# Second attention: the values' product of a step in two halves of 256 queries, with a product for a maximum between them

### Which function is being tuned?

```
Bx, Nx, C = x.shape                      # 4, 1024, 128
hd = C // HEADS                          # 16 heads of 8
scale = hd ** (-0.5)
...
attn = jnp.einsum('bhqd,bhkd->bhqk', q, k) * scale
attn = jax.nn.softmax(attn, axis=-1)
out = jnp.einsum('bhqk,bhkd->bhqd', attn, v)
out = out.transpose(0, 2, 1, 3).reshape(Bx, Nx, C)
return out @ proj_w + proj_b
```

### Which lines change?

The values' product of each odd step (four heads, 512 queries) is issued as two products of 256 queries, half 0 ahead of the odd step's second maximum product and half 1 behind it. The key tile that starts an accumulation (`kt == 0`) stays whole, in the place of half 0. The signal that the product is done moves to the end of half 1. Nothing changes on the other engines, and the arithmetic of each output element is the same.

```diff
--- before.py
+++ after.py
@@ -1147,21 +1147,24 @@
                     last = pe.matmul(bank(first + hh), KS[rows, k0:k0 + P], QM[rows, q0:q0 + BLK], start=True, stop=True)
                 last.then_inc(M["d_fill"], 1)
 
-            def values(u, g, k, nxt):
+            def values(u, g, k, nxt, half):
 
                 qh, kt = k // BT, k % BT
-                pe.wait_ge(M["d_read"], ring(u, 2 * k + 1, nxt) + 1)
-                if k == 0:
-                    pe.wait_ge(M["d_vunit"], u + 1)
-                if kt == 0:
-                    pe.wait_ge(M["d_osb"], u * 2 + qh)
-                for j in range(G):
+                w = BLK // 2 if kt else BLK
+                if half == 0:
+                    pe.wait_ge(M["d_read"], ring(u, 2 * k + 1, nxt) + 1)
+                    if k == 0:
+                        pe.wait_ge(M["d_vunit"], u + 1)
+                    if kt == 0:
+                        pe.wait_ge(M["d_osb"], u * 2 + qh)
+                for j in range(G if kt or not half else 0):
                     s = 2 * k + j // 2
-                    last = pe.matmul(PS[32 * j:32 * j + VW, 6 * BLK:7 * BLK],
+                    p0 = (s % 4) * 2 * BLK + (j % 2) * BLK + half * w
+                    last = pe.matmul(PS[32 * j:32 * j + VW, 6 * BLK + half * w:6 * BLK + (half + 1) * w],
                                      v_unit[g % 2][:, (kt * G + j) * VW:(kt * G + j + 1) * VW],
-                                     PB[:, (s % 4) * 2 * BLK + (j % 2) * BLK:(s % 4) * 2 * BLK + (j % 2 + 1) * BLK],
-                                     start=(kt == 0), stop=(kt == BT - 1))
-                last.then_inc(M["d_pv"], 1)
+                                     PB[:, p0:p0 + w], start=(kt == 0), stop=(kt == BT - 1 and half == 1))
+                if half == (kt > 0):
+                    last.then_inc(M["d_pv"], 1)
 
             def sums_turn(u, qh, which):
                 pe.wait_ge(M["d_osb"], u * 2 + qh + 1)
@@ -1180,16 +1183,19 @@
                     if i >= UNIT_MAX and nxt2:
                         max_scores(u + 2, b + (g + 2) // NG, (g + 2) % NG, i - UNIT_MAX, n, which)
 
+                def value_half(s, half):
+                    k = (s - 3) // 2
+                    if s % 2 and k >= 0:
+                        values(u, g, k, nxt, half)
+                    elif s % 2 and not first:
+                        values(u - 1, (g - 1) % NG, STEPS // 2 - 1, True, half)
+
                 for s in range(STEPS):
                     scores(u, g, s, nxt)
                     take_max(s, 0)
-                    if s % 2:
-                        k = (s - 3) // 2
-                        if k >= 0:
-                            values(u, g, k, nxt)
-                        elif not first:
-                            values(u - 1, (g - 1) % NG, STEPS // 2 - 1, True)
+                    value_half(s, 0)
                     take_max(s, 1)
+                    value_half(s, 1)
                     if s == SUMS_AT[0] and not first:
                         sums_turn(u - 1, 1, sums_at(0, 1) % 3 if nxt else sums_at(u - 1, 1) % 3)
                     if s == SUMS_AT[1]:
@@ -1217,7 +1223,8 @@
                     unit(b, g, False, True, True)
             for g in range(NG):
                 unit(NB - 1, g, False, g < NG - 1, g < NG - 2)
-            values(NB * NG - 1, NG - 1, STEPS // 2 - 1, False)
+            for half in range(2):
+                values(NB * NG - 1, NG - 1, STEPS // 2 - 1, False, half)
             sums_turn(NB * NG - 1, 1, sums_at(NB * NG - 1, 1) % 3)
```

### Where does the old version spend its time?

One profiled execution on the slowest core, in us unless ns is written; L12 is line 12 of the kernel. 1 busy time (PEld: TensorE's weight loads), 2 busy tenths in 40 slices (PEclk: granted clock), 3 DMA queues, 4 the chain that ended last, 5 costly groups with the idle time before them and its releaser, 6 DMA issues.

```text
span 1787.5 us, 24562 instructions
## 1 busy us (share of the span) xinstructions
PE 1444.5 (81%) x7306; PEld 621.8 (35%) x7306; DVE 1064.6 (60%) x2606; ACT 946.7 (53%) x1253; POOL 338.5 (19%) x463
## 2 busy tenths in 40 slices
PE   4656499999989989999999998999999871009992
PEld 2434355555556651222222222222222150005551
DVE  2443466665433328999999998999999066002224
ACT  1233176676644430677777776777777830004441
POOL 3001110010054430000000000000000051754442
PEclk9878599999989995899999999999999975559996
DMA  9400000000013332000000000000000000122215
GB/s 286 120 0 1 0 1 1 1 1 1 1 36 86 85 92 55 1 19 19 19 19 19 19 19 21 19 19 19 19 1 1 24 24 3 53 55 52 57 36 157
DMA packets 71680, 65.24 MB, mean 36 GB/s; under 512 B 8192, under 2 KB 62521, under 8 KB 71175
## 3 DMA queue, kind: packets, MB, share of 16 engines
q1 hardware_dynamic: 67207, 56.27, 11.7%
q0 software_dynamic: 4352, 7.50, 1.4%
HBM read 32.81 MB, written 32.19 MB: 36 GB/s over the span
## 4 chain that ended last, share of the span: by engine, by line
PE 45%; DVE 27%; issue 15%; POOL 6%; ACT 4%; DMA 1%; DVEq 1%; SPq 0%; POOLq 0%; ACTq 0%
DVE m L1668 21%; PE banks L1001 6%; PE banks L1160 5%; PE banks L1069 4%; PE banks L1118 4%; PE banks L1298 3%; POOL slot_rows L613 3%; PE banks L872 3%; PE banks L873 3%; PE banks L874 3%; PE banks L1306 2%; PE banks L866 2%; ACT shared L767 2%; PE banks L1024 2%; PE banks L1147 1%
## 5 line engine op out<-in xcount | busy, mean ns | idle before, releaser
L1668 DVE TENSOR_REDUCE m<-banks 128x1 f32<-128x512 f32 x1024 | 634.5, 684 | 63.1 <-PE banks L1118 62.5
L782 ACT ACTIVATE shared<-banks 128x1024 f32<-128x1024 f32 x512 | 495.3, 1023 | 123.3 <-PE banks L1147 123.3
L1118 PE MATMUL banks<-shared 48*128 48x512 bf16 x1024 | 348.1, 404 | 26.4 <-DMA shared<-k_parts 8.6
L1147 PE MATMUL banks<-shared 51*128 51x512 bf16 x1024 | 261.0, 385 | 25.0 <-ACT shared L767 17.5
L1160 PE MATMUL banks<-shared,v_unit 128*9 128x512 f32 x2048 | 269.3, 598 | 0.9 <-ACT shared L782 0.5
L1118 PEld LDWEIGHTS banks<-shared 48*128 48x128 bf16 x1024 | 84.2, 94 | 429.0 <-DVE m L1668 401.9
L854 ACT ACTIVATE shared<-banks,ffn_b 128x360 f32<-128x360 f32 x96 | 53.8, 560 | 203.6 <-PE banks L1298 203.5
L1001 PE MATMUL banks<-shared,moe_w 128*128 128x512 f32 x288 | 146.7, 592 | 0.0
L1552 DVE TENSOR_TENSOR shared<-shared,banks 128x512 f32<-128x512 f32 x128 | 88.0, 687 | 93.0 <-ACT shared L713 82.1
L704 ACT ACTIVATE shared<-banks 128x512 f32<-128x512 f32 x144 | 85.8, 596 | 88.9 <-PE banks L874 88.9
L866 PE MATMUL banks<-ident,shared 128*128 128x128 f32 x288 | 53.3, 327 | 71.4 <-DVE shared L1355 62.2
(11 more groups left out here) (249 smaller groups left out, 2035.7 us busy)
## 6 DMA issues: line engine op xcount, KB each, us to landing
q_parts<-shared SPq DMA_DIRECT2D x48, 128.0 KB, 2.3
k_parts<-shared SPq DMA_DIRECT2D x48, 128.0 KB, 2.3
shared<-q_parts SPq DMA_DIRECT2D x64, 96.0 KB, 2.6
shared<-k_parts SPq DMA_DIRECT2D x64, 96.0 KB, 2.7
slot_rows<-far_row SPq DMA_DIRECT2D x1, 4455.0 KB, 36.3
shared<-slot_rows SPq DMA_DIRECT2D x8, 556.9 KB, 5.3
token_rows<-zero_row SPq DMA_DIRECT2D x1, 4096.0 KB, 47.2
shared<-token_rows SPq DMA_DIRECT2D x16, 256.0 KB, 5.2
```

What stands on the lines that cost most here:

```text
L782: act.activation(PB[:, (s % 4) * 2 * BLK:(s % 4 + 1) * 2 * BLK], bank(pair_of_banks, 2), ACT.Exp, scale=SCALE1).then_inc(M["d_read"], 1)
L1118: pe.matmul(bank(MAXBANKS[which]), QS[rows, q0:q0 + P], KS[rows, k0:k0 + BLK], start=True, stop=True)\
L1147: last = pe.matmul(bank(first + hh), KS[rows, k0:k0 + P], QM[rows, q0:q0 + BLK], start=True, stop=True)
L1668: dve.tensor_reduce(m_2[:, col:col + 1], bank(MAXBANKS[which]), AX_X, ALU.max).then_inc(M["d_maxread"], 1)
```

### How fast was the old version?

| | before |
|---|---|
| median of 3 runs | 1790.6 us |
| the profiled execution: its time / its span | 1789.28 / 1787.5 us |
| TensorE busy, whole span | 1444.5 us (81%) |
| VectorE busy | 1064.6 us (60%) |
| ScalarE busy | 946.7 us (53%) |
| 775 to 1290 us, inside the second attention: TensorE / VectorE / ScalarE | 484.41 / 471.12 / 389.26 of 515 us, granted clock 1.00 |
| maximum reductions on VectorE (L1668), all | 1024, 63.1 us idle before them |
| values' product on TensorE (L1160), all | 2048 records, 598 ns each |

### Faster or slower?

About level: a run takes 0.35% more time than it did.

The changed kernel takes 1796.76 us, the median of six runs (1795.84 to 1799.63), against 1790.8 us before (1788.57 to 1792.59, six runs). The ratio is 1.0035 with a 95% interval of 1.0022 to 1.0048: a small loss of about 6 us, clear of the noise. The profiled execution of the changed kernel took 1797.44 us, its span is 1795.7 us.

A forecast was written before the change was run, and what follows sets the result against it. The prediction took VectorE to set the pace where the change acts. 0.28 us a half unit times 30 gave 8 us, further pairs 5 us: 1790.6 + 13 = 1803.6, rounded to 1803 us; 8 times in 10 between 1790 and 1822.

The forecast's parts named there:

- the steady stretch: Steps away from the turns: four maxima take 2.48 us, TensorE already waits for VectorE, so splitting relieves nothing.
- the enclosed product: Odd step's second maximum product between the values' halves: stands alone for 0.32 us, no longer starting with the first scores.
- VectorE's gap behind the turn of the maxima: VectorE's 0.83 us wait behind the turn, where nothing hides TensorE's extra time: grows by about 0.13 us.
- The second gap: VectorE's 0.59 us wait around the next values' product: splits in two, earlier maximum gaining 0.4 us, net about +0.05.
- The turn of the sums: Term for the sums' turn in each half unit: adds 0.1 us.
- seven further pairs of steps: Steady-stretch pairs, TensorE needing 2.40 us against 2.48: half a chance of slipping 0.05 to 0.1 us, 5 us on average.
- the branch with a cost: Case where the steady stretch slips by up to 0.1 us instead of barely holding; half a chance.
- The other side: Free changeovers, second maximum 0.45 us sooner, most of 0.59 us gap closes: 1785 us; faster by over 0.2%: 0.11.

### Why was the prediction right in its direction and main mechanism, and high in its size?

The prediction said 1803 us, between 1790 and 1822, with 0.74 for slower. The time is 1796.76 us: slower, inside the range, and 6 us below the forecast.

**The main cause.** In two of the sixteen steps of half a unit a turn stands behind the values' product, and VectorE must wait: for the maxima that come behind the turn, or for the turned sums. The values' product is laid out in column groups, the maximum product in row groups. With the maximum product between its halves TensorE leaves the values' layout twice instead of once ahead of a turn. The two halves take about 1.11 us instead of 0.98, so the turn starts about 0.12 us later and VectorE with it. With the step of the maxima's turn alone split, the half unit took 22.40 us instead of 22.28 and the kernel 1.0018 times the time before; with the step of the sums' turn alone split, the half unit took 22.39 us. Together that is the change's 22.48 us within 0.03. Some 30 half units times 0.20 us is 6 us, the measured 1796.76 - 1790.8; in the profiled pair the 27 half units away from the loop's return lost 5.63 us. That it is the product between the halves and not the halving is shown by the kernel with both halves side by side: 0.98 us from the values to the maximum product and 1790.47 us in all, ratio 1.0002 (0.9992 to 1.0013). That it is this product's other layout is likely but not isolated: a maximum product takes 0.31 to 0.32 us ahead of the values and 0.23 us ahead of its own kind, and no run put a product of the values' own layout between the halves.

The Trainium skill, "TensorEngine Tiling (Array Packing)", section Key Properties, says that changing the tiling mode, not just the tile, drains the engine, and that different tiles can work in parallel. This case's traces agree with both: the maximum product's 0.31 to 0.32 us ahead of the values against 0.23 us ahead of its own kind fit the first, and before the change a maximum product and the scores' first product, in different rows of the array, start together at 1109.13 us.

**VectorE sets the pace of the steady stretch, where it never pauses, so splitting brings nothing there.** Right in what came of it, and only partly in the reason. With only the key tiles away from the turns split, the kernel took 0.9996 (0.9987 to 1.0006) of the time before. But VectorE did pause before the change: maxima started 0.60 us after each other and every fourth after 0.66, when the maximum product behind the values was late, which makes 2.47 us for four where VectorE alone would need 2.40 (an estimate, four times 0.60). The split takes this wait away (seven maxima at 0.60 us in a row), and then the next step's maximum product, later by 0.43 us, makes VectorE wait 0.12 us once in eight maxima. Eight maxima took 4.94 us before and take 4.92 now: a possible gain of 0.07 us in four maxima was there and was used up.

**A half costs 0.55 us, the enclosed product 0.32, and the next step's first maximum product comes 1.96 us after the one ahead of the values; two steps need 2.40 us of TensorE.** Right: 0.55, 0.31, 1.96 (1109.44 to 1111.40) and 2.40 us (1114.36 to 1116.76).

**VectorE's gap behind the turn of the maxima grows by 0.13 us.** Right by starts: from the eight maxima ahead of it to its end it was 5.79 us and is 5.91, although the idle figure grew by 0.20 (0.83 to 1.03).

**The second gap, around the next values' product, splits in two, net +0.05 us.** The gaps came so: 0.16 and 0.40 us in place of 0.59, and the fifth maximum behind the turn starts 3.14 us after the first (1108.68 to 1111.82) instead of 3.08 (1102.14 to 1105.22). But the sixteen maxima behind make this up when nothing else delays them. With the turn's and the next values' key tile alone split they took 9.79 us to the reciprocal (1105.85 to 1115.64) instead of 9.87 (1105.22 to 1115.09), and the half unit was 22.39 us, against 22.40 with the turn's key tile alone. So the term is -0.01 us instead of +0.05. It missed by about 0.06 us a half unit, or some 2 us, and is the main reason why 0.28 us came out as 0.20.

**The turn of the sums adds 0.1 us.** Right by the trace: 0.11 us with that step alone split, seen only as a later reciprocal. With the turn's and the next values' key tile whole again, half the loss stayed though both gaps with an idle figure were as before, so gaps alone do not show this term. The timed runs of that step alone do not show it, as told below.

**Half a chance of 0.05 to 0.1 us in seven further pairs of steps, 5 us on average.** This is the step that missed most. The further pairs add nothing (22.27 us against 22.28 with only their key tiles split): TensorE's 2.40 us for two steps stay inside the 2.46 us that four maxima take, and the branch with a cost didn't come. Taking the mean of the two branches put the forecast where neither of them led. The working was off as well. Of the eight pairs in half a unit one stays whole and three are priced elsewhere, so four are left; seven at a mean of 0.075 us, half a chance and 30 half units give 8 us, and it is four that give the 5. And 1803.6 rounds to 1804. Without this term the sum was 8 us, against 6 measured.

**The other side, an earlier maximum that closes the second gap and makes the kernel faster.** The maximum does come 0.43 us earlier (2.05 us behind the first one after the turn instead of 2.48), but the next one does not, since TensorE still has the second half to do: it comes at 3.14 us instead of 3.08.

Open is a further part of the profiled execution. Around the loop's return at some 1085 us, from the last regular turn gap to the next regular one, the changed kernel took 28.88 us and the one before 27.15, 1.5 us more than the regular 0.20 explains. TensorE sat idle for 2.7 to 3.5 us there in every kernel and then ran at the lower clock (granted 0.50 of full speed, 1.2 GHz) for a while. The stretch is longer the longer that lasted. At about 3 us of lower clock it took 27.15 us before the change, 26.42 with the halves side by side and 26.88 with the turn's and the next values' key tile split. At about 7 us it took 28.88 us in the change and 27.61 to 27.75 in three kernels with fewer splits. At about 10 us it took 29.57 us, in the kernel with the turn's and the next values' key tile whole. So a part of the 1.5 us goes with the moment at which the clock comes back, which kernels with few splits shared; why it differs, and whether the rest is a cost of the splits at the lower clock, one profile of each can't tell.

Open too is the sums' share in the timed runs. With the step of the sums' turn alone split the kernel took 1792.76 us against 1791.72 before in the same rounds, ratio 1.0002 (0.9992 to 1.0012), while 0.11 us a half unit would give 1.0018.

### What carries over to other kernels?

Before cutting an instruction group to let another one in sooner, ask which engine sets the pace there, and what stands behind the group in the same queue. If the other engine has a backlog, arriving sooner is worth nothing, and the changeovers are paid wherever that engine waits for the last instruction of the queue. When products of different layouts share TensorE, keep those of one layout together: halves side by side are free here, halves around a foreign product cost 0.12 us. Where a row says that an engine works without a pause, look at single starts before calling it the one that sets the pace: here every fourth maximum waited 0.07 us for the other engine. Once the sum gives a small slack, forecast the branch that the slack says, and widen the range for the other, instead of averaging the two.

### What did the runs show of the hardware that was not expected?

Float32 products of 256 columns in four column groups are as cheap as those of 512: sixteen records in 0.98 us against eight in 0.98 us, with twice the weight loads and instructions. The idle figure of a row may overstate a delay (0.20 us shown, 0.12 by starts) or show none (the reciprocal 0.1 us later, and 0.07 us ahead of every fourth maximum, with no idle figure), so delays of a tenth of a microsecond are to be read from starts.
